# Two transformer layers on one core: the last normalisation on VectorE, three gates taken up earlier, the first stores in two parts

**Profiler page.** One profiled execution on the slowest core, in us unless ns is written; L12 is line 12 of the kernel. 1 busy time (PEld: TensorE's weight loads), 2 busy tenths in 40 slices (PEclk: granted clock), 3 DMA queues, 4 the chain that ended last, 5 costly groups with the idle time before them and its releaser, 6 DMA issues. The chain is left out here.

```text
span 1229.1 us, 26830 instructions
## 1 busy us (share of the span) xinstructions
PE 1126.0 (92%) x9927; PEld 545.9 (44%) x9927; DVE 894.9 (73%) x1439; ACT 770.6 (63%) x1397; POOL 409.9 (33%) x689
## 2 busy tenths in 40 slices
PE   3379999999999999999999999999997499999998
PEld 2134333444443443434344334343432257777776
DVE  4598999998889998898998889989980152323323
ACT  1227777777777787787778877878777242222321
POOL 3044451555266546626663412522422300000000
PEclk9669999999999999999999999999999779999999
DMA  3321520112211211120131110110100000000000
GB/s 107 119 62 26 149 78 29 27 28 81 50 28 30 79 28 27 54 64 26 33 92 28 27 28 28 40 41 27 28 2 1 1 1 1 17 0 17 0 18 18
DMA packets 35336, 47.35 MB, mean 39 GB/s; under 512 B 8848, under 2 KB 15120, under 8 KB 35216
## 3 DMA queue, kind: packets, MB, share of 16 engines
q1 hardware_dynamic: 34640, 45.61, 13.1%
q10 hardware_dynamic: 576, 0.15, 0.1%
HBM read 30.53 MB, written 14.68 MB: 37 GB/s over the span
## 5 line engine op out<-in xcount | busy, mean ns | idle before, releaser
L730 ACT ACTIVATE probs<-psum 128x512 f32<-128x512 f32 x1152 | 615.0, 605 | 187.9 <-PE psum L616 186.3
L912 DVE TENSOR_REDUCE block_max<-psum 128x8 f32<-128x1024 f32 x576 | 672.4, 1218 | 61.9 <-PE psum L584 57.1
L616 PE MATMUL psum<-q_rows,k_rows 50*128 50x512 bf16 (+3 forms) x1536 | 327.5, 328 | 15.4 <-ACT probs L730 11.9
L639 PE MATMUL psum<-probs,vg 128*32 128x512 f32 (+3 forms) x3072 | 323.2, 500 | 7.0 <-POOL probs L839 3.5
L839 POOL TENSOR_SCALAR_AFFINE_SELECT probs<-probs 128x512 f32<-128x512 f32 (+1 forms) x320 | 173.3, 545 | 465.7 <-ACT probs L730 459.7
L584 PE MATMUL psum<-k_rows,q_rows 48*128 48x128 bf16 (+2 forms) x2560 | 262.7, 265 | 29.8 <-DMA k_rows<-k_split 19.6
L616 PEld LDWEIGHTS psum<-q_rows,k_rows 50*128 50x128 bf16 x1536 | 104.1, 94 | 195.4 <-ACT probs L730 154.0
L584 PEld LDWEIGHTS psum<-k_rows,q_rows 48*128 48x128 bf16 x2560 | 118.1, 95 | 158.7 <-DVE block_max L912 67.6
L1144 DVE SCALAR_TENSOR_TENSOR x<-psum,probs,x 128x128 f32 x256 | 69.1, 343 | 144.8 <-PE psum L1062 144.5
L1084 ACT ACTIVATE probs<-psum 128x1024 f32<-128x1024 f32 x64 | 65.5, 1024 | 152.0 <-PE psum L1049 152.0
L1062 PEld LDWEIGHTS psum<-w_out,probs 128*128 128x128 f32 x1024 | 119.2, 192 | 14.8 <-issue 13.2
(11 more groups left out here) (107 smaller groups left out, 632.0 us busy)
## 6 DMA issues: line engine op xcount, KB each, us to landing
k_rows<-k_split SPq DMA_DIRECT2D x384, 32.0 KB
q_split<-parts SPq DMA_DIRECT2D x24, 256.0 KB, 3.0
k_split<-parts SPq DMA_DIRECT2D x24, 256.0 KB, 3.0
q_rows<-q_split SPq DMA_DIRECT2D x64, 96.0 KB
q_rows<-q_split SPq DMA_DIRECT2D x64, 64.0 KB
q_rows<-q_split SPq DMA_DIRECT2D x64, 32.0 KB
out<-x SPq DMA_DIRECT2D x4, 512.0 KB, 3.2
q_rows<-shift_t SPq DMA_DIRECT2D x64, 8.0 KB
```

What stands on the lines that cost most here:

```text
L616: done = nc.tensor.matmul(m.psum[:, bank, col:col + w], m.k_rows[rows_of(e, True), buf, pair, kb * P:(kb + 1) * P], m.q_rows[rows_of(e, Tr ...
L639: done = nc.tensor.matmul(m.psum[32 * hh:32 * hh + 32, OUT_BANK, q0 % BANK:q0 % BANK + w], m.vg[:, n % 2, kb, hh, :], m.probs[:, (n * len( ...
L730: nc.scalar.activation(out, m.psum[rows, UNIT_AT[number % UNIT_DEPTH], 0:columns], function, **more).then_inc(bank_read, 1)
L912: nc.vector.tensor_reduce(out, blocks, axis=AX.X, op=ALU.max).then_inc(ring_read, 1)
```

**Old kernel.**

| what | us |
|---|---|
| median of 3 runs | 1233.88 |
| the runs | 1234.03, 1223.72, 1233.88 |
| the profiled execution | 1230.84 |
| its span | 1229.1 |
| set-up, to the first statistics | 0 to 18.1 |
| first score matmul | 52.3 |
| first exponential | 85.1 |
| last exponential ends | 947.6 |
| gates | 971.4 to 996.1 |
| experts | 996.4 to 1229.1 |

**Task.**

```python
x = x + attention0(layernorm(x))     # 16 heads of 8, causal softmax, one 128x384 projection, one out projection
x = x + fft_mix(layernorm(x))        # FFT over features, a sparse complex weight, inverse FFT, real part, bias
x = x + attention1(layernorm(x))     # 16 heads of 8, causal softmax, 8x8 weights for q, k, v, out projection, bias
x = x + experts(layernorm(x))        # gate below, 8 experts 128 -> 256 -> 128 with gelu

logits = gelu(xt @ wg1 + bg1) @ wg2                  # 4096 tokens, 32 hidden, 8 experts
gates  = softmax(logits), the two largest kept, the rest 0
y      = sum over e of gates[:, e] * (gelu(xt @ w_in[e]) @ w_out[e])
```

**Change tried.** Three edits, and a table of the order that is new from its second line on. First, `on_vector` sends `rstd` and `norm` of the last normalisation (s = 3, batch 3) to VectorE. Second, `steps_between` takes the gates of batches 0 to 2 up between the steps of the last batch: the gate of batch 0 ahead of the last output (in the table two x ahead of the last `vvv`), logits 0, gate 1, logits 1 and gate 2 behind the last `norm`, and only then the two turns of batch 3, logits 2, gate 3 and logits 3. Third, batch 0's stores are split: heads 0 to 3 first, with a semaphore of their own, `first_stored`, for which group 0's loads wait; the other twelve heads behind these loads. In the other lines of the table every letter has the same count as before in all, but stands elsewhere; the shifts H of the later groups stand further ahead of their group's first u, and the scores run further ahead.

```diff
@@ LINES 28, 31 and 32 @@
-    "uvruvuruuvcruruuvOuruuvruvuruuvcruuruvruuuvruruuuvruuuruvuuHuurruvuruw",
+    "uruvuvruuruvcruurvuOuruuvruuvruuuvcruruuuvHuvruruuvruuuruvruuuruvruruuw",
...
-    "uvruvuruuvcruuruvOuruuruvuvruuruvcuruurvuruvuruuruvruuuuvuuHuuvuuu",
-    "uuvuvuuvcuuuvOuuuvvuuuvcuuuvuuuuvuuuuvuuuuvuuuuvuuuvvvcOxxxxxxxxxxxxxxxxxxxxx",
+    "uxuvruvuruxruvcruuurvuOuruuvruuvruuuvcuuuvHuvuuuvuuuuvuuuuvuuu",
+    "uuvuvuuvcuuuvOuuuvvuuuvcuuuvuuuuvuuuuvuuuuvuuuuvuuuxxvvvcOxxxxxxxxxxxxxxxxxxx",
@@ def steps_between(): @@
-    for b in range(B):
+    for b in range(B - 1):
         steps += mixing(1, b)
-    for b in range(B):
-        steps += [("gate", b, 0), ("gate", b, 1), ("logits", b)]
+    last = mixing(1, B - 1)
+    hidden = [[("gate", b, 0), ("gate", b, 1)] for b in range(B)]
+    logits = [("logits", b) for b in range(B)]
+    steps += hidden[0] + last[:7] + [logits[0]] + hidden[1] + [logits[1]] + hidden[2] + last[7:]
+    steps += [logits[2]] + hidden[3] + [logits[3]]
...
+def on_vector(s, b):
+
+    return s == 0 or (s, b) == (3, B - 1)
@@ SyncE, kind "store" and kind "rows" @@
+                    heads, done = (slice(0, GH), first_stored) if (layer, b) == (0, 0) else (slice(0, HEADS), stored)
                     for part in range(PARTS):
-                        sp.dma_start(dest[part, b], m.parts[:, which, part, :]).then_inc(stored, 16)
+                        sp.dma_start(dest[part, b, heads], m.parts[heads.start * DH:heads.stop * DH, which, part, :]).then_inc(done, 16)
                 elif kind == "rows":
                     n = item[1]
-
-                    sp.wait_ge(stored, past(STORES * (n // GROUPS + 1)))
+                    if n == 0:
+
+                        sp.wait_ge(first_stored, past(STORES))
+                    else:
+
+                        sp.wait_ge(stored, past(STORES * (n // GROUPS + 1)))
                     if n >= GROUPS:
...
                     load_rows(m, sp, n, rows_loaded)
+                    if n == 0:
+                        for which, dram_parts in enumerate((m.q_dram[0], m.k_dram[0])):
+                            dest = dram_parts.rearrange("h r d (b t) -> r b h d t", b=B)
+                            for part in range(PARTS):
+                                sp.dma_start(dest[part, 0, GH:HEADS], m.parts[GH * DH:P, which, part, :]).then_inc(stored, 16)
@@ GpSimd @@
-                elif kind == "rstd" and item[1] > 0:
+                elif kind == "rstd" and not on_vector(*item[1:]):
...
-                elif kind == "norm" and item[1] > 0:
+                elif kind == "norm" and not on_vector(*item[1:3]):
@@ VectorE @@
-                elif kind == "rstd" and item[1] == 0:
+                elif kind == "rstd" and on_vector(*item[1:]):
...
-                elif kind == "norm" and item[1] == 0:
+                elif kind == "norm" and on_vector(*item[1:3]):
```

More of the change, by code:

```diff
@@ L145 @@
-    "uvruvuruuvcruuruvOuruuruvuvruuruvcuruurvuruvuruuruvruuuuvuuHuuvuuu",
-    "uuvuvuuvcuuuvOuuuvvuuuvcuuuvuuuuvuuuuvuuuuvuuuuvuuuvvvcOxxxxxxxxxxxxxxxxxxxxx",
+    "uuuruxxxxuruuruvuuuvvuuuvcuuuvuxuuvruruxuruvuruxruurvuruxruuvrxuruuxuwrvrvxxHvcrrxxxO",
+    "uurxrxuuruuruuvruxxruuvuvruuruvcxuruxurvurxxxxxuuvuururuvuuuuvuuuuvuuxuwvvrxrvrxcHxOxrxxr",
+    "uuuruxruxuruvruuruxruurxvuvruxxrxxuruvcuuruvxrxuuvrurxuuuvururuuvuHuuurruvuruw",
+    "uvruvuruuvcruuruvOuruuvruvuruuvcruuruvruuuvruruuuvruuuruvuuHuurruvuruw",
@@ new lines @@
+    "uvruvuruuvcruuruvOuruurxuvruvuruxruvcruuurvruuvruruuuvuruxxuuuvuHuruvuuuwrrvvx",
+    "uruuvcruuuruOuruuvrurxuuvvruuuvcruxurxvruuvruruxxuruuvruxxuuuHvuruuuvuruuwrvvx",
+    "uruuvcruuruOuuruvrxuruuvuruvruuxvcrxuruvruxxruuvruruxruuurvuxHuuvrxuruxxuruvruuxrxuw",
+    "urvuvruruxxruurvcxrxuuOuuruvruuvxxruvruuuvcxrxruuuvurxuvHuuuvruruuuvruuruuruvuruw",
+    "uruvuruuvruuruvcuruurvuOuruuvvruxruuruvcruxuruvHuuuvruruvuruuvruuurvuruuwr",
+    "uuvruuvruuvcruuruvOuruuvvruuuvcruruuvruruuvuruuxxuuuvuHuruvuuurvuruuwr",
@@ new lines @@
+    "uuvuruvruuuvcrrxuuuvOuruuruuvrxuuvruuvcruuurxvruxruuruvuruxruvxuHuuvruruuvruw",
+    "uuvruvruuuvcruruuvOuruuvvruuuvcruruuvruruuvruuuruvruxxuuuHvuruuuvuruuwrvvx",
+    "uruuvcruuruOuuruvrxuruuvuruvruuxvcrxuruvruxxruuvruruxruuurvuxHuuvrxuruxxuruvruuxrxuw",
+    "urvuvruruxxruurvcxrxuuOuuruvruuvxxruvruuuvcxrxruuuvurxuvHuxruruvuruxurvuruuruuruuvruwr",
+    "uuvvruuuvcruuruvOuruuvruvuruuvcruuruvuruuxxuuuvuHuruvuuvxruuururuuruw",
+    "uuruvrxuruuvuruvruuvcruuurvxOuxruruvuuvruxxruruvcuxxuuvuuHuvuruuvruuvrurxuuvruw",
@@ new lines @@
+    "uuruuruuruvrxuuvruuvcruuruvxOuruxruvuruvuruvcruxxruuvuruxHuuvruruxruuvruuuvruwr",
+    "uuvrxuxxruruuvvruuxruuvcruuruvxOuruxxruuruvuruvuruvcruxxxxxxHuvxruruxuvruruxuvruruuvruruuwvr",
+    "uuvuvruruuvcuruurvuOuruuvruuvruxxuuuvcHuruuvxuvruuruvruuuvrxuuruuruuruw",
+    "uvrxuruxuvruvuruxrxuvcruuurvuOuruuvruuvruxxuuvcuHuruvuvxuruuvruuruvruuuvrxuruuw",
+    "uruuruuruvuvrxuurxuvcruuruvOuruxxruvuruvruxruvcruxHuuvxruruxxuruvruxrxuuruvruruxxruuvruw",
+    "uxxruruvxxuruuvvruuruvcrxuuuvOxuuHuvrurvxuxruurvcuurxvruuvruruuvruruuvruuuruvruuuwr",
@@ new lines @@
+    "uruvuvruuruvcruuuxxuuuvuHuOuuuvxvruruuvcuruurxvuruvurxuuvruruxruuurvruuvruw",
+    "uxruvruvuruuvcruuruvOuruuvuruvuruvcuuHuvruruvuruuuvruruuuvruruuurvuruuwr",
+    "uuvuruvruuvcruuurvOuruuvruxuruvuruvcxHuuvruruvuruuuvruruuuvruruuurvuruuwr",
+    "uuvuruvruuvcruuurvOuruuvruuxxuuuvuvcHuruuvxruuvruuuvrxuruuvruuuruuruvxruwr",
+    "uxuvruvuruxruvcruuurvuOuruuvruuvruuuvcruruuvHuvruruuvruuuruvruuuruvruruuw",
+    "uruvuvruuruvcuruurvuOuruuvruuvruuuvcruruuvHuvruruuvruuuruvruuuruvruruuw",
+    "uruvuvruuruvcuruurvuOuruuvruxruuuvruvcruxuvHruuruvruuvruuuruvruruuurvuruuwr",
@@ L147 @@
+    "uuvuruvruuvcruuurvOuruuvruuxxuuuvuvcHuruuvxruuvruuuvrxuruuvruuuruuruvxrur",
+    "uxuvruvuruxruvcruuurvuOuruuvruuvruuuvcuuuvHuvuuuvuuuuvuuuuvuuu",
+    "uuvuvuuvcuuuvOuuuvvuuuvcuuuvuuuuvuuuuvuuuuvuuuuvuuuxxvvvcOxxxxxxxxxxxxxxxxxxx",
 )
```

32 lines of the change are left out of this document (2 added, 30 removed).

**Effect.** The kernel now needs 1.0% less time.

The changed kernel took 1219.08 us in the median of 9 runs, the kernel before 1229.20 in 9 runs beside it: a ratio of 0.990, 95% interval 0.987 to 0.992. It is faster by 1.0%. The runs of the kernel before spread from 1223.72 to 1236.42 us, those of the changed kernel from 1217.47 to 1221.24. The forecast was 1208 us, with 1202 to 1214 as its likeliest span; the time lies outside that span, and in the stated range of 1196 to 1221, near its upper end. The profiled execution took 1220.89 us, its span 1219.2.

The account below looks back on a forecast made before the run. TensorE and VectorE, both nearly full, bound the long stage; what ends it sooner counts one for one. 1230.84 - 1.3 (stores) - 18.9 (end) - 2.3 (order) = 1208.3 us, called 1208; likeliest 1202 to 1214, range 1196 to 1221.

Parts of the forecast that it names:

- the prediction's own sign: Forecast is wrong if first score to last exponential, 895.4 us before, changes by more than 6 us either way.
- two rivals at 1218 and 1220: 1218: six reductions find no room on VectorE, chance 0.10; 1220: gates run at the lower clock throughout, chance 0.08.
- the experts: Last stage, untouched by the change: gain taken as 0, at most 4.7 us if the clock stays up.
- the 12 that the prediction took for telling: About 1%, 12 us, is what a measurement can tell from no change; faster means below 1221.5 us.
- First stores: At the start, loads wait for only a quarter of the bytes: gain 1.3 us, bounds 3.0 gain to 0.6 loss.
- Gate of batch 0: Ahead of the last values, a table load and two gelus on ScalarE delay the last copy by 1.24 us.
- Normalisation and gates: At the stage's end, normalisation on VectorE takes 4.9 us, not 10.57; with early gates, experts start 18.9 us sooner.
- The order between: Between the ends, earlier shifts save 2.3 us of 4.6 waits; six earlier reductions cost 0 to 7.3, taken as 0.
- less by VectorE: Six earlier reductions find no room on VectorE, +7.3 us, and shifts give nothing: 1218 us, chance 0.10.
- The masks: Slower rival: masks queue on GpSimd behind normalisation halves, up to 3.2 us late each: 1255 us, chance 0.05.

Follow-up runs that it names:

- the second profile: The changed kernel run and profiled once more, nothing altered: 1218.49 us, ratio 0.988 to the kernel before.
- the maximum: Changed kernel with VectorE's cast of the shift made by a maximum over a one-element axis instead of a copy: 1218.83 us, ratio 0.987.

**Why the prediction was right, and where it was wrong.**

The sign is right, and both ends did what was forecast by the mechanism forecast. The stretch between them did not: by the prediction's own sign, a change of more than 6 us either way, that part is wrong, at +12.7 instead of -2.3. That the time stayed in the range is partly luck: the range reached up to 1221 for the sake of two rivals at 1218 and 1220, the ends and the experts gave 2.4 us more than forecast, and of the 12.7 us some 3 come from falls of the clock that no rival had. Beside the 1229.20 of the nine runs the gain is 10 us, less than the 12 that the prediction took for telling; the interval, 0.987 to 0.992, tells it from no change.

**First stores.** Right in sign and place: the first load went out at 42.22 (forecast 42.1). From the first store to the first load it is 6.08 to 6.12 us in all kernels with split stores, 7.27 and 7.08 in the two without, a gain of 1.0 to 1.2. By the rule of the Trainium skill (DMA: Bandwidth & Descriptors, on why a DMA increments its semaphore by 16) stores with 4 in front run on 4 of the 16 engines, and the prediction's estimate by it was a gain of 0.8, the load at 42.6. The trace agrees with the rule, where the sum had not taken it: the engines' share was 0.25 to 0.26 from 38 to 41 us, 0.97 to 1.01 before from 38 to 40. The estimate was too slow in the rate, 78 GB/s for four engines; they moved 88 to 100. At some 96, 393 KB take 4.1 us, an estimate, as long as the six issues, which end 4.06 us after the first began. So the sum came out although its 0.2 us for a store's bytes, at the rate of all engines, was wrong. What stores of as few bytes on all engines would give was not tried.

**Gate of batch 0.** The delay of the last copy was 0.91 us, not 1.24. The table load took what was said, 1.28; the gelus took 1.25 instead of 1.49, 0.01 behind it, and the copy started 0.09 us ahead of the second gelu's end. The drain of the Trainium skill (ScalarE: Activation LUTs, What ACT_TABLE_LOAD costs) did not show, so 1.28 stood.

**Normalisation and gates.** 19.5 us from projection to experts where 20.5 were forecast; TensorE was 1 us behind VectorE (forecast 0.6), so gate 2 covers that much of VectorE's gain, as forecast. With the gates early the normalisation still gave 6.7 us (35.19 to 28.46), and with the gates last 3.4, where TensorE has nothing to cover it with and the clock was lower.

**The order between: this step failed.** It had two terms. The shifts' waits were to fall from 4.6 us to half; the trace after has

```profile
PEld psum L634 <- DMA q_rows<-shift_t: 4.1, 8, 0.8
```

so 0.5 us, not 2.3. And of the scores taken earlier it said that they cost between nothing and 7.3 us, and took 0, since VectorE is 55 us idle in that stretch. That 0 is the term that failed: the idle time, one tenth, was not to be had, and seven scores more cost 8.3 us, all that they take on VectorE. It is time in which VectorE waits for TensorE's scores, as the page after has it for the reductions (it answers to the earlier trace rows; busy and mean, then the idle time ahead of them):

```profile
L930 DVE TENSOR_REDUCE block_max<-psum 128x8 f32<-128x1024 f32 x576 | 672.3, 1218 | 70.4 <-PE psum L602 67.0
```

In the last line with scores, what was taken away had been nearly hidden, so 1.1 to 1.7 us came back at most. The new table keeps 5 to 8 scores ahead for some ten groups, with the shifts that stand earlier, and the shifts bought 0.5 us. The rival "less by VectorE" named this mechanism and 1218 us, and was given a chance of only 0.10.

**What neither forecast nor rivals had.** TensorE's clock falls inside the full stretch too, and differently in two profiles of the same kernel. Up to output 19 the first stood 3.0 us behind the second: near 497 us its clock fell further (0.58 and 0.74 from 495 to 505, against 0.76 and 0.90), and near 577 us it fell in the first alone; behind each of the two places the first lost 1.5 us on the second. The prediction priced the clock only at the end, where TensorE has gaps.

**The masks** did not queue: weight loads waited 23.8 us for GpSimd instead of 20.2.

The 12.7 us of the profiled execution are thus 7.64 with the seven scores up to the 860th unit (as the second profile has it), 3.01 more up to there for the falls of the clock, 0.43 behind it, where a fall took back what the missing scores gave, and 1.64 by which the old table itself took longer with the edits than in the kernel before (896.99 against 895.35), which stays open. The old table with the three edits, 1210.31 us, beats both kernels (2.0% under the kernel before on its chip): the three edits are worth what the forecast gave the change, without the table that came with it.

**What to carry to other kernels.**

An engine that is 90% busy between many small waits can be full: here what was moved onto it cost its whole duration, and what was moved away from a place where the engine idled anyway gave little. When a change brings several edits and a newly written order, time the order by itself; here it took back half of what the edits gave, and no share of busy time on the page showed it. In such an order, compare two kernels at points where both have done the same work, not at marks that the order moves.

**What the runs showed of the hardware.**

The cast of the shift on VectorE, started while GpSimd subtracts (2.13 us), was held until GpSimd had done: 0.18 us became 1.85 and 2.07. The Trainium skill (SBUF — State Buffer, SBUF: two separate sides) says that the two engines share a pair of ports as an exclusive lock, taken by a VectorE instruction in a mode that uses both ports, or, against a GpSimd instruction that reads SBUF, with two inputs in SBUF, and that whoever comes second waits for the whole instruction. The trace agrees on the subtraction with two inputs, which was held (1.64 and 1.86 us), and the maximum with one input, through in 0.19. The cast has one input and was held; that it runs in such a mode is not shown by any row.

TensorE's clock fell to its lower level in a stretch where TensorE was busy 4.2 of every 5 us, in one run and not in another of nearly the same program; from output 29 to 30 that cost 2.1 and 3.4 us. The end of the stage does better with work spread over it: 0.82 of the clock with the gates between the steps, 0.61 with the same gates behind them. What the lower clock costs is seen in the two ends without the edits: the same 65 matmuls kept TensorE busy 12.53 us at 0.50 and 7.96 us at 0.75.

Stores with 4 heads in front kept 0.25 to 0.26 of the DMA engines busy and moved 88 to 100 GB/s from 38 to 41 us; with 16 in front it was 0.97 to 1.01 and 330 to 344 GB/s from 38 to 40.
